# AdaLN block on one core: the last token tile's down projection in two halves of 128 columns

## The edit

For tiles 0 to 6 nothing changes. The last tile's 11 matmuls are issued twice: first for output columns 0 to 127 into its own bank, then for columns 128 to 255 into the bank of tile 0, once VectorE has read that one. VectorE multiplies and adds each half on its own, and the last store waits for one count more.

```diff
--- before.py
+++ after.py
@@ -242,7 +242,7 @@
             ov = out.rearrange("(p t) d -> p t d", t=TILES)
             stores = [(0, 2), (2, 4), (4, 6), (6, 7), (7, 8)]
             for t0, t1 in stores:
-                sp.wait_ge(out_ready, t1)
+                sp.wait_ge(out_ready, t1 + 1 if t1 == TILES else t1)
                 sp.dma_start(ov[:, t0:t1, :], x[:, t0:t1, :]).then_inc(out_stored, 16)
             sp.wait_ge(out_stored, 16 * len(stores))
 
@@ -684,11 +684,12 @@
 
             dve.wait_ge(rows_ready, 2)
             for t in range(TILES):
-                dve.wait_ge(down_done, t + 1)
-                nc.vector.tensor_tensor(x[:, t, :], down_bank[t][:, 0:D], rows[:, 1, :], ALU.mult
-                                        ).then_inc(ffn_scaled, 1)
-                dve.wait_ge(ffn_scaled, t + 1)
-                nc.vector.tensor_tensor(x[:, t, :], x[:, t, :], x1[:, t, :], ALU.add).then_inc(out_ready, 1)
+                for part, cs in enumerate([slice(0, D)] if t < TILES - 1 else [slice(0, P), slice(P, D)]):
+                    dve.wait_ge(down_done, t + part + 1)
+                    nc.vector.tensor_tensor(x[:, t, cs], (down_bank[0] if part else down_bank[t])[:, cs], rows[:, 1, cs], ALU.mult
+                                            ).then_inc(ffn_scaled, 1)
+                    dve.wait_ge(ffn_scaled, t + part + 1)
+                    nc.vector.tensor_tensor(x[:, t, cs], x[:, t, cs], x1[:, t, cs], ALU.add).then_inc(out_ready, 1)
 
 
         @block.gpsimd
@@ -1005,21 +1006,25 @@
                     pe.wait_ge(hid_ready, len(ORDER) - 1)
                 if t == 6:
                     pe.wait_ge(hid_ready, len(ORDER))
-                for j in range(HC):
-                    n = HC * (t // (TILES // NH)) + j
-                    pe.wait_ge(hid_hi_ready, n + 1)
-                    if j == FULL:
-                        pe.wait_ge(hid_lo_ready, n)
-                    last = nc.tensor.matmul(down_bank[t][:, 0:D], hid_hi[:, j, t * P:(t + 1) * P], w3q[:, j, :],
-                                            start=(j == 0), stop=(j == FULL))
-                    if j < FULL:
-                        if n == 0:
-                            pe.wait_ge(hid_lo0_ready, 1)
-                        else:
+                for c0, c1 in ([(0, D)] if t < TILES - 1 else [(0, P), (P, D)]):
+                    into = down_bank[0] if t == TILES - 1 and c1 == D else down_bank[t]
+                    if t == TILES - 1 and c1 == D:
+                        pe.wait_ge(ffn_scaled, 1)
+                    for j in range(HC):
+                        n = HC * (t // (TILES // NH)) + j
+                        pe.wait_ge(hid_hi_ready, n + 1)
+                        if j == FULL:
                             pe.wait_ge(hid_lo_ready, n)
-                        nc.tensor.matmul(down_bank[t][:, 0:D], hid_lo[:, j, t * P:(t + 1) * P], w3q[:, j, :],
-                                         start=False, stop=False)
-                last.then_inc(down_done, 1)
+                        last = nc.tensor.matmul(into[:, c0:c1], hid_hi[:, j, t * P:(t + 1) * P], w3q[:, j, c0:c1],
+                                                start=(j == 0), stop=(j == FULL))
+                        if j < FULL:
+                            if n == 0:
+                                pe.wait_ge(hid_lo0_ready, 1)
+                            else:
+                                pe.wait_ge(hid_lo_ready, n)
+                            nc.tensor.matmul(into[:, c0:c1], hid_lo[:, j, t * P:(t + 1) * P], w3q[:, j, c0:c1],
+                                             start=False, stop=False)
+                    last.then_inc(down_done, 1)
 
 
 def rope_tables():
```

## The computation

```python
def reference(X, W_in, b_in, W_out, b_out, w1, w2, w3, c, wmod):    # X [1, 1024, 256]
    sa, ca, ga, sb, cb, gb = split(silu(c) @ wmod)                  # six rows of 256
    ga, gb = sign(ga) * max(|ga|, 0.25), sign(gb) * max(|gb|, 0.25)
    h = layernorm(X) * (1 + ca) + sa
    Q, K, V = split(h @ W_in.T + b_in)
    Q, K = rope(Q, 128), rope(K, 128)
    A = sum over tokens of (K / |K|) * V
    x = X + ga * ((A * Q) @ W_out.T + b_out + h)
    h = layernorm(x) * (1 + cb) + sb
    q = lambda w: clip(round(w / mean|w|), -1, 1)
    hidden = sigmoid(h @ q(w1).T) * (h @ q(w2).T)                   # 704 wide
    return x + gb * (hidden @ q(w3).T)
```

## Baseline

| | before |
|---|---|
| median of 3 runs | 86.43 us (86.33 to 87.17) |
| the profiled execution | 87.04 us, span 85.2 us |
| TensorE clock granted | 1.000 in the whole span |
| busy: PE / PEld / DVE / ACT / POOL | 91% / 77% / 83% / 60% / 22% |
| down projection, matmuls L1013 and L1020 | 10.7 us (x48) and 9.9 us (x40) busy |
| VectorE's product L688 and sum L691 | 3.4 us (x8) each |
| store of the last tile | 128 KB, 1.9 us from issue to landing |

### Its profile

How to read it: one execution, slowest core, us unless ns; L and a number is a source line. 1 busy time by engine, 2 the same in 40 slices (tenths; PEclk the granted TensorE clock), 3 DMA queues, 4 the chain that set the end, 5 groups by cost and what they waited for, 6 DMA issues and landing times. The chain is left out here.

```text
span 85.2 us, 1352 instructions
## 1 busy us (share of the span) xinstructions
PE 77.5 (91%) x439; PEld 65.9 (77%) x439; DVE 70.5 (83%) x185; ACT 51.2 (60%) x96; POOL 18.4 (22%) x34
## 2 busy tenths in 40 slices
PE   3989899999999999989994799999999999999940
PEld 2749576887888887958884599888788878999930
DVE  2044899969999999999999789869999999998560
ACT  0631626969998449999945493989867388400000
POOL 4004070644322082000054402566000000000000
PEclk9999999999999999999999999999999999999999
DMA  0899999999600000000000000000000000003351
GB/s 18 149 360 420 416 399 413 416 407 405 268 4 0 0 0 0 4 0 0 0 8 0 0 0 0 0 0 0 0 0 12 0 0 0 0 0 130 116 185 62
DMA packets 3322, 8.93 MB, mean 105 GB/s; under 512 B 370, under 2 KB 754, under 8 KB 3316
## 3 DMA queue, kind: packets, MB, share of 16 engines
q1 hardware_dynamic: 3168, 8.78, 27.3%
q10 hardware_dynamic: 148, 0.07, 0.4%
HBM read 7.81 MB, written 1.05 MB: 104 GB/s over the span
## 5 line engine op out<-in xcount | busy, mean ns | idle before, releaser
L971 PE MATMUL bank<-hm_hi,w12q 128*128 128x512 f32 (+1 forms) x52 | 14.8, 366 | 0.0
L971 PE MATMUL bank<-hm_lo,w12q 128*128 128x512 f32 (+1 forms) x52 | 14.4, 358 | 0.0
L704 POOL TENSOR_TENSOR rstd<-var_eps,minus_half 128x2 f32<-128x2 f32 x8 | 6.4, 795 | 30.5 <-DVE neg_mean L410 30.5
L271 ACT ACTIVATE hm<-bank,mod,scale 128x256 f32<-128x256 f32 x16 | 8.2, 565 | 4.5 <-PE bank L774 3.6
L1013 PE MATMUL bank<-w3q,hid_hi 128*128 128x256 f32 x48 | 10.7, 283 | 0.0
L971 PEld LDWEIGHTS bank<-hm_lo,w12q 128*128 128x128 f32 x52 | 9.1, 188 | 1.7
L971 PEld LDWEIGHTS bank<-hm_hi,w12q 128*128 128x128 f32 x52 | 9.0, 188 | 1.4
L1020 PE MATMUL bank<-w3q,hid_lo 128*128 128x256 f32 x40 | 9.9, 283 | 0.0
L400 DVE BATCH_NORM_STATS2 stats<-x 128x6 f32<-128x256 f32 x16 | 6.0, 417 | 4.2 <-DMA x<-x_in 4.1
L380 ACT ACTIVATE sig<-bank 128x512 f32<-128x512 f32 (+1 forms) x12 | 7.1, 593 | 3.3 <-PE bank L971 3.3
L373 ACT ACTIVATE hid_hi<-hid 128x512 fp32r<-128x512 f32 (+1 forms) x12 | 7.6, 631 | 2.3 <-DVE hid L660 2.0
(11 more groups left out here) (105 smaller groups left out, 162.2 us busy)
## 6 DMA issues: line engine op xcount, KB each, us to landing
w<-w_in SPq DMA_DIRECT2D x2, 704.0 KB, 9.4
wm<-wm_in SPq DMA_DIRECT2D x3, 256.0 KB, 5.3
wm<-wm_in SPq DMA_DIRECT2D x1, 768.0 KB, 12.0
w<-w_in SPq DMA_DIRECT2D x1, 768.0 KB, 15.1
out<-x SPq DMA_DIRECT2D x3, 256.0 KB, 2.1
x<-x_in SPq DMA_DIRECT2D x2, 256.0 KB, 5.5
w_kv<-w_kv_in SPq DMA_DIRECT2D x1, 512.0 KB, 6.1
x<-x_in SPq DMA_DIRECT2D x1, 512.0 KB, 7.1
```

What stands on the lines that cost most here:

```text
L271: nc.scalar.activation(hm[:, k, pair_cols(i)], turn_bank[layer][i][:, k * 2 * P:(k + 1) * 2 * P], ACT.Identity, bias=mod[:, shift_c, k:k + ...
L704: nc.gpsimd.tensor_tensor(rstd[:, layer, pair], var_eps[:, layer, pair], minus_half[:, :], ALU.pow).then_inc(rstd_ready, 1)
L971: last = nc.tensor.matmul(up_bank[n % 3][m][:, cs], w12q[:, k, c0[m]:c0[m] + P], t[:, k, h * N + cs.start:h * N + cs.stop], start=(i == 0 ...
```

## Forecast, written ahead of the run

The prediction took TensorE to bound the last 1.5 us of computation. Its terms, +1.17 us for TensorE, -0.28 us for VectorE and -0.05 us for the drain, summed to +0.84 us, or 87.3 us, range 86.9 to 89.8.

## On the chip

New time over old: 1.012, so slower.

| | before | after |
|---|---|---|
| median, 6 runs each | 86.75 us (86.33 to 87.17) | 87.93 us (87.26 to 88.13) |
| ratio after / before | | 1.012, 95% interval 1.0079 to 1.0162 |
| profiled execution / its span | 87.04 / 85.2 us | 87.87 / 86.1 us |
| first to last matmul start of the down projection | 71.32 to 81.76 = 10.44 us | 71.36 to 82.89 = 11.53 us |
| last matmul's start to the end of VectorE's last sum | 1.19 us | 0.92 us |

The account below looks back on a forecast made before the run.

Parts of the forecast that it names:

- the one for TensorE: Last tile of the down projection: 22 narrow pairs take 2.49 us in place of 1.32 us, +1.17 us, all on the path.
- the one for the drain: After the last matmul: perhaps 0.05 us comes off because that matmul drains fewer columns.
- TensorE is what ends the kernel there: Last 1.5 us of computation: TensorE issues 256-column matmuls 0.12 us apart and VectorE only waits for it.
- A pair costs 0.113 us: Last tile: a weight load and narrow matmul take 0.113 us; the load, as long for 128 columns as for 256, sets spacing.
- VectorE's gain: After the last matmul: two operations of 128 columns remain, each 0.28 us against 0.42, so 0.28 us comes off.
- The main rival: Last tile: narrow float32r matmuls take two passes of 0.111 us, +3.3 us, 89.7 us; chance about three in ten.
- The rival on the other side: Last tile: float32r weight loads hide fully, spacing halves to 0.06 us, only VectorE's gain is left, 86.1 us; no chance given.
- the three outcomes named: Whole kernel: faster by over 1% 0.02, within 1% 0.30, slower by over 1% 0.68.

## Review

### Why the prediction was right

The kernel was forecast 0.84 us slower (87.3 us, range 86.9 to 89.8) and measured 1.2% slower, 87.93 us, inside the range. The main cause: halving the last tile's 11 matmuls of 256 columns makes 22 pairs of a 128-column weight load and a matmul, and the pairs are still 0.112 us apart, where the wide ones were 0.120. From first to last matmul start the down projection went from 10.44 to 11.53 us, +1.09 us, and only 0.27 us came back on VectorE. That makes +0.82 us, closer to the forecast than its terms were: the one for TensorE was 0.08 us too large and the one for the drain 0.05 us that wasn't there, and these errors offset each other. So the mechanism was right and the closeness of the sum is in part luck.

1. TensorE is what ends the kernel there, and what is added to it lies on the path. Right. With the matmul split alone, in one bank and with VectorE's operations whole, the stage took 11.52 us and the kernel 88.03 us, 1.4% slower than before (0.6 to 2.1). The forecast speaks of the last 1.5 us of computation; from the last tile's first matmul to the end of the last sum it was 2.4 us, which changes nothing in its sum.
2. A pair costs 0.113 us however narrow the matmul, since the weight load sets the spacing. The forecast took this from plain f32 matmuls of 1 and 128 columns elsewhere in the kernel (its 0.111 us for 128 columns is 0.112 when worked out, 0.67 us over 6); float32r behaved the same. Forecast +1.17 us, measured +1.09: most of the difference is that the first narrow matmul started 0.06 us after the last wide one, and only from then on did each step take 0.112 us. Two runs show that the spacing hangs on the weights. With 32 moving columns in place of 128 in the second half it stayed 0.11 us. With 64 weight columns in place of 128, which also halves each matmul's output rows, it fell to 0.060 us. The Trainium skill, page "TensorE: Matmul & The Clock Gate", section "LDWEIGHTS (loading the stationary operand)", puts a load at its columns over 1.2, in ns, which is 107 for 128 columns and 53 for 64. The trace agrees for 128 to about 5 ns (0.112 us). With 64 it has 0.060 us, just above what that page gives. There the 128 moving columns probably set the spacing: it is half of the 0.120 us that 256 of them took. No run tested it. The section "Back-to-back issue gap" of that page has about 81 ns for each matmul of 128 columns in a sustained stream; these float32r matmuls with a new load each measured 0.112 us, and the measurement decides.
3. VectorE's gain: 0.28 us, from operations of 0.28 us in place of 0.42. Right: from the last matmul's start to the end of the last sum it took 1.19 us before and 0.92 after, 0.27 us less. It exists only because the first half's product and sum ran behind the second half's matmuls. With VectorE's operations split alone, behind whole matmuls, they took 1.15 us in place of 0.88.
4. Another 0.05 us because the last matmul drains fewer columns. This term failed. The last product started 0.31 us after the last matmul's start before (81.76 to 82.07) and 0.31 us after (82.89 to 83.20); with 32 columns it was still 0.30 us (82.23 to 82.53).
5. The main rival, two passes for narrow float32r matmuls and 89.7 us, did not occur. The 128-column matmuls have one record each, 0.112 us apart, not two: the profile after has 11 matmul records more than the one before (450 and 439), as many as matmuls were added. It had three chances in ten and is what stretched the range upward to 89.8. The rival on the other side, a spacing of 0.06 us with full weights, did not occur either.
6. The absolute time was 0.6 us above the forecast. About 0.3 us of that is the baseline: the forecast started from 86.43 us, the median of three runs, and six runs gave 86.75. The ratio makes the slowdown 0.7 to 1.4 us, and the traces' 0.9 us of span lies in it. The rest is within the scatter of runs (87.26 to 88.13). The interval of the slowdown reaches to both sides of 1%, so it doesn't settle whether the likeliest of the three outcomes named, slower by over 1% (0.68), came true, though the estimate of 1.2% lies in it.

### What to carry to other kernels

Before cutting a matmul's moving columns, look for the spacing of narrow matmuls in the profile: if each loads its own 128 columns of weights, they cost 0.11 us a pair here with 1, 32 or 128 moving columns, so halving 256 columns nearly doubles TensorE's work instead of sharing it out. Overlapping half of a vector tail of 0.88 us returned 0.27 us, less than the 1.09 us that eleven more weight loads cost on the ending path. A tail split by itself, with nothing to hide one half behind, made it 0.27 us longer.

### What the runs showed of the hardware that was not expected

The delay from the start of the last matmul of a group to the start of the VectorE product that waits for it hardly depended on the moving columns: 0.31 us with 256, 0.31 with 128, 0.30 with 32. With 64 weight columns and 128 moving ones it was 0.26 us (82.49 to 82.75), where VectorE had finished the operation before only 0.04 us earlier. And the weights can set the pace of narrow matmuls: with 128 moving columns the spacing was 0.112 us for 128 weight columns and 0.060 us for 64, in one stage at a granted clock of 1.00. Which of the two sets it can be seen from the start of a weight load: together with the matmul before it where the moving columns are the longer part (256 columns, 0.120 us apart), 0.05 us after it where the load is (128 columns). With 64 weight columns it was together, so there the moving columns were probably the limit again.
